# A mixture-of-experts kernel: where the first chunk's weight sums, splits and DRAM sums stand in each engine's order

**Trace summary.** How to read it: one execution, slowest core, us unless ns; L and a number is a source line. 1 busy time by engine, 2 the same in 40 slices (tenths; PEclk the granted TensorE clock), 3 DMA queues, 4 the chain that set the end, 5 groups by cost and what they waited for, 6 DMA issues and landing times.

```text
span 1681.8 us, 18879 instructions
## 1 busy us (share of the span) xinstructions
PE 1622.6 (96%) x7120; PEld 1339.4 (80%) x7120; DVE 1225.4 (73%) x1619; ACT 798.5 (47%) x881; POOL 1098.8 (65%) x286
## 2 busy tenths in 40 slices
PE   7989888889999999899999998999999999999999
PEld 6768777767888888788888887888888888888887
DVE  5988888896666777966667796666677977767561
ACT  5365555444555556545555555555555423232120
POOL 5677766768888888788888887888888611110000
PEclk9989999989999999999999999999999999999999
DMA  6788998646556855375676556558855698433320
GB/s 254 240 259 237 276 295 227 219 172 244 206 180 247 298 198 193 127 294 193 238 267 219 199 192 232 201 197 256 298 200 194 158 230 182 107 94 100 101 63 1
DMA packets 114266, 340.09 MB, mean 202 GB/s; under 512 B 9344, under 2 KB 77056, under 8 KB 77312
## 3 DMA queue, kind: packets, MB, share of 16 engines
q1 hardware_dynamic: 111728, 321.06, 56.6%
q0 software_dynamic: 2448, 17.83, 5.8%
HBM read 272.76 MB, written 71.34 MB: 205 GB/s over the span
## 4 chain that ended last, share of the span: by engine, by line
PE 75%; DVE 11%; issue 6%; ACT 4%; DMA 2%; POOL 2%; SPq 0%; DVEq 0%; ACTq 0%
PE bank_b L761 14%; PE bank_b L763 14%; PE bank_b L765 14%; PE bank_e L761 7%; PE bank_e L763 7%; PE bank_e L765 7%; DVE gated L1004 5%; PE bank_a L763 4%; PE bank_a L765 4%; PE bank_a L761 4%; DMA raw<-we 2%; ACT right_high L580 2%; POOL right_low L509 1%; DVE x_raw L941 1%; DVE left_low L946 1%
## 5 line engine op out<-in xcount | busy, mean ns | idle before, releaser
L509 POOL TENSOR_TENSOR right_low<-raw,right_high 128x2048 fp32r<-128x2048 f32 (+1 forms) x241 | 1006.0, 4193 | 348.2 <-ACT right_high L580 348.1
L761 PE MATMUL bank_b<-right_high,left_high 128*128 128x512 f32 x1280 | 506.0, 395 | 35.8 <-ACT terms L644 32.0
L763 PE MATMUL bank_b<-right_low,left_high 128*128 128x512 f32 x1280 | 504.0, 394 | 0.0
L765 PE MATMUL bank_b<-right_high,left_low 128*128 128x512 f32 x1280 | 503.6, 393 | 0.0
L580 ACT ACTIVATE right_high<-raw 128x2048 fp32r<-128x2048 f32 (+1 forms) x247 | 415.3, 1696 | 65.2 <-PE bank_e L765 47.8
L761 PEld LDWEIGHTS bank_b<-right_high,left_high 128*128 128x128 f32 x1280 | 244.2, 191 | 90.4 <-ACT terms L644 34.9
L765 PEld LDWEIGHTS bank_b<-right_high,left_low 128*128 128x128 f32 x1280 | 243.8, 190 | 51.5
L763 PEld LDWEIGHTS bank_b<-right_low,left_high 128*128 128x128 f32 x1280 | 244.2, 191 | 50.7
L761 PE MATMUL bank_e<-right_high,left_high 128*128 128x512 f32 x640 | 252.1, 394 | 10.5 <-POOL right_low L509 10.5
L1004 DVE SCALAR_TENSOR_TENSOR gated<-bank_a,gate,gated 128x512 f32<-128x512 f32 x384 | 257.0, 744 | 0.5
L763 PE MATMUL bank_e<-right_low,left_high 128*128 128x512 f32 x640 | 251.5, 393 | 0.0
(11 more groups left out here) (69 smaller groups left out, 1393.7 us busy)
## 6 DMA issues: line engine op xcount, KB each, us to landing
raw<-we SPq DMA_DIRECT2D x96, 1024.0 KB, 5.3
raw<-spare SPq DMA_DIRECT2D x96, 1024.0 KB, 4.8
blocks<-gated SPq DMA_DIRECT2D x32, 1024.0 KB, 9.5
x_raw<-blocks SPq DMA_DIRECT2D x256, 128.0 KB, 2.9
spare<-raw SPq DMA_DIRECT2D x15, 1024.0 KB, 5.1
spare<-x_raw SPq DMA_DIRECT2D x14, 1024.0 KB, 9.6
raw<-wt SPq DMA_DIRECT2D x32, 256.0 KB, 5.7
raw<-we POOLq DMA_DIRECT2D x7, 1024.0 KB, 8.3
```

The source lines that it names most:

```text
L509: nc.gpsimd.tensor_tensor(right_low[b][:, k, :], slots[slot(m)][:, k, :], right_high[b][:, k, :].bitcast(F32), ALU.subtract).then_inc(low_ ...
L761: nc.tensor.matmul(bank[:, :], lhs_high[:, k, :], right_high[b][:, k, :], start=opens and k == 0, stop=False, skip_group_check=not opens)
L763: nc.tensor.matmul(bank[:, :], lhs_high[:, k, :], right_low[b][:, k, :], start=False, stop=False, skip_group_check=not opens)
L765: last = nc.tensor.matmul(bank[:, :], lhs_low[:, k, :], right_high[b][:, k, :], start=False, stop=k == KQ - 1, skip_group_check=not opens)
```

**Timings so far.**

| what | before |
|---|---|
| median of 3 runs | 1687.73 us (1687.33 to 1690.35) |
| the profiled execution: its time, its span | 1683.61 us, 1681.8 us |
| TensorE matmul busy | 1622.6 us, 96% of the span |
| VectorE busy | 1225.4 us, 73% |
| GpSimd busy | 1098.8 us, 65% |
| ScalarE busy | 798.5 us, 47% |
| mean granted TensorE clock | 0.982 of full |
| the hardware DMA queue | 321.06 MB, 56.6% of 16 engines |

**Computes.**

```python
B, D, H, E, T, HT = (2048, 1024, 1024, 8, 4, 512)        # x is (2048, 1024), everything float32
expert_out = relu(einsum('bd,ehd->bhe', x, We))            # 8 experts of 1024 x 1024
gate = softmax(einsum('bd,ted->bet', x, Wg), axis=1)       # over the 8 experts, for each of 4 tasks
gated = einsum('bhe,bet->bht', expert_out, gate)
h1 = relu(einsum('bht,tkh->bkt', gated, Wt1))              # 4 towers of 1024 x 512
out = einsum('bkt,tk->bt', h1, Wt2)
```

**Patch.**

- First chunk, VectorE: the sum T4 is made after the weighing of C11 and W22's low part, where it was the first thing of the step.
- First chunk, ScalarE: T4's high part comes after both copies of the fourth product (`copy_v`), where it came ahead of them; left operands 2 and 3 of the next chunk are split later.
- GpSimd makes all low parts of the first chunk in two pieces of 128 x 1024, each signalled by itself.
- The DRAM sums of step 0 are issued after the first chunk's last step and in the second chunk, where they were in steps 2 to 5. So that they are there in time, the second chunk visits its first four expert pairs in the order 1, 2, 3, 0.
- At the edge from chunk 0 to 1, VectorE makes the sums of x and three left low parts later, and GpSimd makes left parts A22 and S4 later and in the other order.
- In step 0 ScalarE's exponential stands ahead of two relus.

```diff
@@ -12,6 +12,7 @@
 P = 128
 N = 512
 B = 32
+
 
 
 
@@ -42,7 +43,7 @@
 LEFT_OF_QUARTER = ((A11, A21), (A12, A22), (A11, A21), (A12, A22))
 
 LEFT_ORDER = ((A11, A21, A12, A22, S1, S2, S4, S3),) + (tuple(range(7)),) * 3
-LOW_BY_POOL = ((S3,), (S4, A22), (S4, A22), (S4, A22))
+LOW_BY_POOL = ((S3,), (A22, S4), (A22, S4), (A22, S4))
 LOW_BY_DVE = ((A11, A21, A12, A22, S1, S2, S4),) + ((A11, A12, S1, S2, S3),) * 3
 
 
@@ -171,12 +172,20 @@
         def operand(S, j):
             return S * QUARTERS + j if S < 1 else FIRST + (S - 1) * PRODUCTS + j
 
+
+        def turn_of(S):
+            c, s = S // STEPS, S % STEPS
+            return (s + 1) % PAIRS if c == 1 and s < PAIRS else s
+
         def step_of(m):
             return (m - FIRST) // PRODUCTS + 1, (m - FIRST) % PRODUCTS
 
         LOOP = operand(STEPS, 0)
 
         def pieces(m):
+            return 2 if m < operand(STEPS, 0) or high_pieces(m) == 2 else 1
+
+        def high_pieces(m):
             return 2 if m < FIRST or m < EXPERT_RIGHTS and step_of(m)[0] % STEPS == STEPS - 1 else 1
 
         def slot(m):
@@ -199,7 +208,7 @@
             if not summed(m):
                 loads[slot(m)] += 16 if m < EXPERT_RIGHTS else P // B * 16
                 came[m] = loads[slot(m)]
-            heads.append(heads[m] + pieces(m))
+            heads.append(heads[m] + high_pieces(m))
             lows.append(lows[m] + (0 if low_on_dve(m) else pieces(m)))
             lows_by_dve.append(lows_by_dve[m] + low_on_dve(m))
 
@@ -223,7 +232,7 @@
             return sum(len(by[d]) for d in range(c)) + by[c].index(j) + 1
 
         def high(m, piece):
-            return heads[m] + piece + 1
+            return heads[m] + (piece if high_pieces(m) == 2 else 0) + 1
 
         def wait_sum(engine, S, j):
             if j == T1 or j == T3 and S < STEPS - 1:
@@ -313,7 +322,7 @@
                                      wt1_rows[at:at + B, q % 2 * KQ * N:(q % 2 + 1) * KQ * N]).then_inc(raw_in[b], 16)
                     return
                 S, j = step_of(m)
-                s = S % STEPS
+                s = turn_of(S)
                 if j in SPARE:
                     at = s * 4 + SPARE[j]
                     if s == 0:
@@ -470,7 +479,7 @@
         first_banks = {C11: bank_a, C21: bank_b[1], C12: bank_e, C22: bank_b[0]}
 
         def tile_and_expert(S, k, h):
-            return h if k in (C11, C12) else 2 + h, 2 * (S % PAIRS) + (k in (C12, C22))
+            return h if k in (C11, C12) else 2 + h, 2 * (turn_of(S) % PAIRS) + (k in (C12, C22))
 
         def x_blocks(c):
             upper, lower = slice(0, HALF_ROWS), slice(HALF_ROWS, ROWS)
@@ -552,24 +561,30 @@
                 if S + 2 < STEPS:
                     add_w12(S + 1, T3)
                 right_lows(operand(S + 1, W21))
-                if 1 < S < 6:
-                    add_to_first_spare((T1, T3, T2, T4)[S - 2])
+            add_to_first_spare(T1)
+            add_to_first_spare(T3)
             for m in range(operand(STEPS, T1), RIGHTS):
                 S = step_of(m)[0]
-                if S < ALL_STEPS and S % STEPS == 0 and m == operand(S, T1):
-                    left_lows(S // STEPS, S4)
-                    left_lows(S // STEPS, A22)
+                if S < ALL_STEPS and S % STEPS == 0:
+                    if m == operand(S, T2):
+                        left_lows(S // STEPS, A22)
+                    if m == operand(S, T3):
+                        left_lows(S // STEPS, S4)
                 right_lows(m)
+                if m == operand(STEPS, T4):
+                    add_to_first_spare(T2)
+                if m == operand(STEPS + 1, T4):
+                    add_to_first_spare(T4)
 
         @block.scalar
         def _(act):
             def right_highs(m):
                 if m >= RIGHTS:
                     return
-                b, some = m % RING, KQ // pieces(m)
+                b, some = m % RING, KQ // high_pieces(m)
                 if m >= RING:
                     act.wait_ge(job_done, used(m - RING))
-                for piece in range(pieces(m)):
+                for piece in range(high_pieces(m)):
                     k = slice(piece * some, (piece + 1) * some)
                     if m == 0 and piece == 0:
                         act.wait_ge(half_in, 16)
@@ -675,10 +690,10 @@
                 w22_negative(0)
                 w11_negative(1)
                 right_highs(operand(1, W11))
+                gate_exp(0)
                 first_relu(C21, 0)
                 first_relu(C21, 1)
                 right_highs(operand(1, W21))
-                gate_exp(0)
                 left_highs(0, S3)
                 right_highs(operand(1, T1))
                 first_relu(C12, 0)
@@ -719,14 +734,18 @@
                 next_left(S, 1)
                 copy_p5(S, 0)
                 copy_p5(S, 1)
-                right_highs(at + 2)
-                next_left(S, 2)
+                if S >= STEPS:
+                    right_highs(at + 2)
+                    next_left(S, 2)
                 copy_v(S, 0)
                 if S % STEPS == 0:
                     gate_exp(S // STEPS)
                 copy_v(S, 1)
+                if S < STEPS:
+                    right_highs(at + 2)
                 right_highs(at + 3)
-                next_left(S, 3)
+                if S >= STEPS:
+                    next_left(S, 3)
                 act.wait_ge(c22_added, step(S, 0))
                 relu_of(bank_a[0])
                 act.wait_ge(c22_added, step(S, 1))
@@ -1045,8 +1067,6 @@
                 edge = s == STEPS - 1 and not final
                 if S == STEPS - 1:
                     weight_sum(S, T3)
-                if c == 0:
-                    weight_sum(S, T4)
                 add_c11(S, 0)
                 add_c11(S, 1)
                 if s == 0:
@@ -1056,15 +1076,14 @@
                     weigh(S, C11, h, bank_a[h])
                 if 1 <= S < STEPS - 1:
                     w22_lows(S)
+                if c == 0:
+                    weight_sum(S, T4)
                 if 0 < c < CHUNKS - 1 and s in (4, 5, 6):
                     x_sum(c + 1, S1 + s - 4)
-                if edge and c == 0:
-                    x_sum(1, S1)
-                    x_sum(1, S2)
-                    x_sum(1, S3)
                 if edge:
                     left_lows(c + 1, A11)
                     left_lows(c + 1, A12)
+                if edge and c:
                     x_sum(c + 1, S4)
                     left_lows(c + 1, S1)
                 if final:
@@ -1083,11 +1102,16 @@
                     gt_lows(2)
                     gt_lows(3)
                     turn(4)
-                if edge:
+                if edge and c == 0:
+                    for j in SUMS:
+                        x_sum(1, j)
+                if edge and c:
                     left_lows(c + 1, S2)
                 add_c12(S, 0)
                 add_c12(S, 1)
-                if edge:
+                if edge and c == 0:
+                    left_lows(1, S1)
+                if edge and c:
                     left_lows(c + 1, S3)
                 if final:
                     gt_lows(4)
@@ -1096,8 +1120,12 @@
                 if final:
                     turn(5)
                     gt_lows(5)
+                if edge and c == 0:
+                    left_lows(1, S2)
                 for h in range(2):
                     weigh(S, C21, h, bank_b[S % 2][h])
+                if edge and c == 0:
+                    left_lows(1, S3)
                 if final:
                     turn(6)
                     gt_lows(6)
```

**Outcome.** The edit saved 2.8% of the run time.

| what | before | after |
|---|---|---|
| median | 1687.53 us (4 runs) | 1640.78 us (4 runs, 1639.21 to 1641.55) |
| ratio | | 0.9723, 95% interval 0.9702 to 0.9744 |
| the profiled execution: time, span | 1683.61, 1681.8 us | 1641.54, 1639.7 us |
| TensorE matmul busy | 1622.6 us | 1607.0 us |
| span less busy (TensorE idle) | 59.2 us | 32.7 us |

The change makes the kernel 46.8 us faster, 2.8%. The span fell by 42.1 us, in two parts: TensorE idles 26.5 us less, and the same 7120 matmuls take 15.6 us less of busy time, as fewer of them run at the 1.2 GHz level behind a wait. The first row's medians lie 4.7 us further apart than the two profiled spans; what follows is read from the profiled executions, and adds up to 42.1.

What follows compares the result with a forecast made beforehand. TensorE, 96% busy, was taken as the bound, leaving its idle time and clock to win. 30 us of waits plus 12 us of clock less 10 us of new waits gave 32 us: 1656 us predicted, range 1642 to 1675.

Steps and rivals of the forecast that it cites:

- The bound: Whole kernel: TensorE is 96% busy and bounds it, so only its idle time and its clock can be won.
- The sum up to the first edge: First chunk and its edge: 30 us of waits won, 12 us of clock, 10 us off for new waits: 32 us.
- What took them away: First chunk's steps: taking VectorE's T4 sum and ScalarE's T4 high part off the copies' path saves up to 9.4 + 1.9 us each.
- leave busy steps for less busy ones: DRAM sums of step 0: all the forecast said of their move, with no gain in us given.
- The first edge: Edge of the first chunk: most of TensorE's 3.9 us wait for VectorE's C22 sum goes.
- The clock: First chunk: granted clock recovers as waits go, 2 us for each of six steps, 12 us.
- The 10 us taken off for new waits: Each step: T4's operand, its store and the next W21 load come later, smaller GpSimd pieces add instructions; 10 us lost.
- The rival, W21's load as a wait of 5 us in each step: Seven steps: T4's low part and W21's load cost 49 us against 42 won, 1695 us; slower was given 0.06.

Runs made afterwards that it cites:

- run 1532: Not a run's label: both kernels execute 1532 matmuls up to the gate stage of chunk 1, before in 408.8 us and after in 377.4.

**Why the prediction was right in direction and too small.**

The main cause, outright: the time came from two places that do not depend on each other. (1) The four DRAM sums that the kernel before issued in steps 2 to 5 of the first chunk are out of them: done alone on the kernel before, this took 1685.12 us to 1656.53 us. (2) GpSimd no longer makes two left low parts ahead of T1's right low part at a chunk's start: alone, 1685.78 us to 1668.45 us. The two gains, 28.6 and 17.3 us, sum to 45.9 us, and the whole change gives 46.8. That they meet so closely is in part luck: the first has an interval of some 17 to 37 us, and by the profiled spans the two are 27.9 and 12.3 us of 42.1. The two parts alone were not run together, but the traces place them apart: the first shortens the stretch up to the gate stage of chunk 1 (TensorE's matmuls for the gates' logits, early in that chunk) by 26.8 us, the second the stretch from there on by 10.6. The first gain is secured twice: VectorE's later T4 sum with ScalarE's new order, done alone on the kernel before, took it to 1662.79 us and so wins 23 us of the same waits. In the changed kernel, putting the DRAM sums back costs 7.9 us (1648.64), and undoing T4's place, GpSimd's pieces and ScalarE's order of T4 together costs 2.1 us (1642.87; one of its four runs took 1659.1).

- **The bound: right.** The forecast took TensorE's idle time and its clock as all there was to win. Idle fell by 26.5 us and the matmuls' busy time by 15.6 us, together the span's 42.1 us.
- **The sum up to the first edge: right in size.** Up to the gate stage of chunk 1 both kernels run 1532 matmuls, before in 408.8 us and after in 377.4: 20.0 us less idle time and 11.4 us less busy time, 31.4 us, where the forecast had 30 - 10 and 12, 32 us. The 32.0 us of waits for the fourth product's copies lost 27.7 us, 27 by the forecast. What it credited this to is another matter.
- **What took them away: one of two sufficient parts was credited, and the other was priced at nothing.** This is a step that failed. The forecast gave this to VectorE's T4 sum, which lasted 9.42 us at the head of the step behind GpSimd, and to ScalarE's order, and gave the DRAM sums' move nothing (they "leave busy steps for less busy ones"). The mechanism is there: the sum moved behind C11's weighing, with ScalarE's order, wins 23 us alone. But it is not needed for the result. With T4's sum first again, GpSimd's low parts whole and T4's high part ahead of the copies, all else as changed, the kernel took 1642.87 us against 1640.78. Once the DRAM sums are gone from these steps, VectorE's sum at the head of the step took 3.2 to 4.0 us in steps 3 to 6 and not over 9. The two overlap: of the 32.0 us of waits for the copies 12.9 are left with the DRAM sums' move alone and 7.4 with T4's later sum and ScalarE's order alone, so their single gains must not be added.
- **How the DRAM sums did it: shown in part.** GpSimd issues them, between W21's and T1's low parts. In the kernel before (GpSimd's timeline, at the start of step 6) the issue and its neighbours were these rows:

```profile
279.07 6.74 POOL L509 TENSOR_TENSOR right_low<-raw,right_high 128x2048 fp32r<-128x2048 f32 x1 [1.45 <-ACT right_high L580]
285.74 0.86 POOL L531 DMA_DIRECT2D spare<-spare  x1
286.32 4.95 POOL L509 TENSOR_TENSOR right_low<-raw,right_high 128x2048 fp32r<-128x2048 f32 x1
```

  T4's sums of the kernel before, steps 2 to 6, from VectorE's timeline:

```profile
118.33 4.01 DVE L963 TENSOR_TENSOR raw<-raw,x_raw 128x2048 f32<-128x2048 f32 x1
...
156.91 9.41 DVE L963 TENSOR_TENSOR raw<-raw,x_raw 128x2048 f32<-128x2048 f32 x1
...
207.30 4.26 DVE L963 TENSOR_TENSOR raw<-raw,x_raw 128x2048 f32<-128x2048 f32 x1
...
247.87 9.25 DVE L963 TENSOR_TENSOR raw<-raw,x_raw 128x2048 f32<-128x2048 f32 x1
```

  Steps 3 to 6 each have such an issue ahead of them, and three of them have a sum of over 9 us (step 6's was 9.42; step 4's began when GpSimd's second instruction ran already, so only one was left to wait for). Step 2 has none ahead, and 4.01 us. With the DRAM sums moved away alone, steps 3 to 6 had 3.2 to 3.3 us. GpSimd's run then stood earlier against VectorE: in step 6 T4's sum began 3.6 us after GpSimd's first instruction, where it was 2.2 us.

  This offset alone is not the rule, but the issue ahead parts all the rows of steps 2 to 6. In the three kernels that issue DRAM sums there and have T4's sum first (the kernel before, it with the left parts' order alone, and with ScalarE's order alone), ten of the twelve sums with an issue ahead began 2.2 to 3.0 us into GpSimd's run and stood through both instructions (8.6 to 9.5 us); the other two began 7.1 us in and took 4.3. The eighteen sums with no issue ahead, in these kernels and in the three without early DRAM sums and with whole low parts, began 2.8 to 3.6 us in and got in after one instruction, every time (3.2 to 4.0 us). Step 6 side by side: with an issue ahead (ScalarE's order alone changed) 2.9 us in and 8.70 us long, with none (the three parts undone in the changed kernel) 2.9 us in and 3.85 us long. Step 1 shows that an issue is not needed where the sum starts early: none is ahead, the sum began 0.3 to 0.4 us in and took 11.2 to 11.3. Why the issue has this effect stays open, and no run parts the issue on GpSimd from the DMA traffic it starts.

  A second, smaller path is DMA: with T4's sum late, early DRAM sums cost 7.9 us, in waits for W21's low part. Ahead of the longest, 4.9 us, ScalarE stood 8.4 us for a load of weights.
- **The missed term: the starts of chunks 2 and 3.** This is the other step that failed, and the one that made the forecast too small. The forecast's rows of waits ended at 420 us, and its sum had nothing for GpSimd's new order of the left parts. The list of changes names that order only at the edge from chunk 0 to 1, but the diff has it for every chunk (`S % STEPS == 0`). TensorE waited at chunks 2 and 3 for T1's low part, 4.3 and 4.2 us, with the clock's loss behind; both waits are gone. From the gate stage of chunk 1 to the end the kernel took 1273.0 us before and 1262.3 after, 10.7 us of the span's 42.1, and it took 1262.3 to 1262.4 in each run with the new order and 1271.9 to 1273.0 in each without. The forecast fell short by 14.8 us: 10.7 for this term, 4.7 because the medians lie further apart than the profiled spans, less 0.6 in the stretch up to there.
- **The first edge: wrong.** Most of its 3.9 us for VectorE's C22 sum was to go. It went and came back as 3.9 us for a left low part, and a wait of 2.0 us for a right low part grew to 3.9. In all, TensorE waits 13.0 us at this edge (290 to 380 us) against 14.3 before (300 to 420 us).
- **The clock: right.** 12 us were forecast for the first chunk, and the matmuls up to the gate stage of chunk 1 were busy 11.4 us less; the other 4.2 us of the 15.6 belong to the missed term.
- **The 10 us taken off for new waits: right in sum, half of it in another place.** The new waits come to 11.4 us. W21's low part, which the forecast named, costs 5.6 us more than before (5.2 us in seven pieces between 50 and 300 us, where it was 0.5, and 0.9 at the edge). The other 5.8 us are those at the edge, for a left and a right low part. No wait for T4's own operand shows.
- **The rival, W21's load as a wait of 5 us in each step,** did not come: the waits there are 0.7 us each. It does show when T4's sum is moved and the DRAM sums are not: 12.5 us in three waits, with T4's later sum and ScalarE's order alone on the kernel before.

The Trainium skill, "SBUF — State Buffer", section "SBUF: two separate sides", says that VectorE with two SBUF inputs and GpSimd share a port pair under an exclusive lock, held by the one that starts first for its whole instruction. These traces agree as to the single instruction: T4's sum alone takes 2.3 us, and 3.2 to 4.0 us where it waits for the end of one GpSimd instruction, which is lengthened in turn. They also show the sum held through two GpSimd instructions, 9.4 us, longer than the 7.0 us that a wait for one whole instruction of 4.7 us would make.

**What to carry to other kernels.**

When a change moves several things that all touch one wait, one undone part that costs nothing does not show that the part is idle: try each part alone on the old kernel too, since parts that overlap look worthless when undone and each look like the cause when done alone. Read the waits over the whole kernel, not only where the change seems to act: an order written "for every chunk" is paid and won once per chunk. Split two traces at a mark that both have, such as the start of a gate stage: a gain that lies behind the mark cannot come from a part that acts ahead of it. Where GpSimd and VectorE both work from SBUF, look for an operation of VectorE that lasts several times its usual length, and at what GpSimd runs and issues just then.

**What the runs showed of the hardware that was not expected.**

- A VectorE sum of 128x2048 with both inputs in SBUF took 2.28 us with GpSimd idle, 3.2 to 4.0 us when it got in behind one running GpSimd instruction of 4.7 us, and 8.6 to 9.5 us when it stood behind two (11.2 to 11.3 us in step 1, where it began at the start of the first of the two). Whether it stood behind one or two went with an accumulating DMA that GpSimd had issued one instruction ahead of the two, in steps 2 to 6: ten of twelve sums with such an issue ahead stood behind two, none of eighteen without. In step 1 of the changed kernel, with GpSimd in halves and T4 first, it took 13.5 us, from within one run of four halves to the end of the next.
- With half-sized GpSimd instructions (2.4 us each) VectorE got in after one of them in steps 2 to 6, 3.6 us for the sum, but not in step 1. The sum of GpSimd's time is unchanged (1098.8 us before, 1095.6 after).
- TensorE's waits cost more than their length: with 26.5 us less idle time the same matmuls were busy 15.6 us less, as the granted clock rose from 0.982 to 0.997.
